# Weighted sum of a third: three visits of two key chunks in place of six visits of one

### What does this kernel compute?

```python
content = jnp.einsum('bhnd,bhmd->bhnm', q + u_bias[None, :, None, :], k)
pos_score = jnp.einsum('bhnd,mhd->bhnm', q + v_bias[None, :, None, :], p)
pos_score = relative_shift(pos_score)
attn = jax.nn.softmax((pos_score + content) * scale, axis=-1)
out = jnp.einsum('bhnm,bhmd->bhnd', attn, v).transpose(0, 2, 1, 3).reshape(B, N, C)
```

### What does the change do?

A visit takes two consecutive key chunks, eight matmuls; the visits stand in slots 3, 5 and 7 of each eight, and slots 2, 4 and 6 have none. The matmuls, their order and their waits are the same.

```diff
-PV_FROM = 2
+PV_FROM = 3
+VISIT = 2
...
-            def weigh(b, m, j):
+            def weigh(b, m, j0):
...
-                if j == 0:
+                if j0 == 0:
                     pe.wait_ge(expd, count(b, SLOTS_B, THIRD * (m + 1)))
...
-                for hh in range(GROUP):
-                    last = pe.matmul(ps_out[hh * VW:(hh + 1) * VW, 0:cols_], v_ones[u % UNITS][:, j, hh, :],
-                                     probs_t[m % 2][0:TP, hh, j, 0:cols_], start=(j == 0), stop=(j == TILES - 1))
-                if j == TILES - 1:
+                for j in range(j0, j0 + VISIT):
+                    for hh in range(GROUP):
+                        last = pe.matmul(ps_out[hh * VW:(hh + 1) * VW, 0:cols_], v_ones[u % UNITS][:, j, hh, :],
+                                         probs_t[m % 2][0:TP, hh, j, 0:cols_], start=(j == 0), stop=(j == TILES - 1))
+                if j0 + VISIT == TILES:
                     last.then_inc(weighed, 1)
...
-                j = n % THIRD - PV_FROM
-                if 0 <= j < TILES and exists(b, n - THIRD, SLOTS_B):
-                    weigh(b, n // THIRD - 1, j)
+                j0 = n % THIRD - PV_FROM
+                if j0 >= 0 and j0 % VISIT == 0 and exists(b, n - THIRD, SLOTS_B):
+                    weigh(b, n // THIRD - 1, j0)
```

### Where does the old version spend its time?

How to read it: one execution, slowest core, us unless ns; L and a number is a source line. 1 busy time by engine, 2 the same in 40 slices (tenths; PEclk the granted TensorE clock), 3 DMA queues, 4 the chain that set the end, 5 groups by cost and what they waited for, 6 DMA issues and landing times.

```text
span 957.5 us, 20725 instructions
## 1 busy us (share of the span) xinstructions
PE 852.1 (89%) x7026; PEld 542.4 (57%) x7026; DVE 727.0 (76%) x1395; ACT 690.7 (72%) x992; POOL 260.7 (27%) x207
## 2 busy tenths in 40 slices
PE   3559899999999999999999999999999989999844
PEld 2325555665656656665666556565656546565533
DVE  4228778888788978888788879888787876889651
ACT  2457777887878787887878787787878786885521
POOL 6524013422135212532135212522131210102021
PEclk9669999999999999999999999999999999999995
DMA  4599999999899988999899988999899988998100
GB/s 126 129 343 374 379 363 286 378 386 352 271 366 357 377 297 288 376 362 344 270 368 366 371 289 301 351 363 342 269 368 360 349 286 258 389 368 317 49 17 15
DMA packets 131966, 292.50 MB, mean 305 GB/s; under 512 B 17290, under 2 KB 37368, under 8 KB 131888
## 3 DMA queue, kind: packets, MB, share of 16 engines
q1 hardware_dynamic: 75312, 150.73, 47.6%
q10 hardware_dynamic: 49152, 130.70, 36.3%
q0 software_dynamic: 7424, 9.97, 3.5%
HBM read 139.12 MB, written 133.58 MB: 285 GB/s over the span
## 4 chain that ended last, share of the span: by engine, by line
PE 61%; DVE 13%; ACT 8%; DMA 7%; issue 6%; POOL 1%; SPq 1%; ACTq 1%; DVEq 0%; POOLq 0%
PE ps_turn L733 17%; PE ps_out L748 12%; PE ps_key L721 10%; PE ps_pos L709 8%; DVE s_shifted L1209 7%; DMA s_shifted<-scratch_raw 3%; ACT s_raw L939 3%; PE ps_side L685 2%; DMA scratch_raw<-s_raw 2%; PE ps_side L638 2%; PE ps_side L695 2%; DVE s_shifted L1213 2%; PE ps_side L645 1%; PE ps_side L656 1%; ACT s_probs_t L959 1%
## 5 line engine op out<-in xcount | busy, mean ns | idle before, releaser
L1209 DVE CUSTOM_DVE_ANT_0 s_shifted<-ps_key,s_shifted 128x708 f32<-128x708 f32 (+1 forms) x384 | 342.5, 892 | 133.5 <-PE ps_key L721 124.5
L959 ACT ACTIVATE s_probs_t<-ps_turn 118x768 f32<-118x768 f32 (+1 forms) x384 | 292.2, 761 | 94.4 <-PE ps_turn L733 86.7
L939 ACT ACTIVATE s_raw<-ps_pos 128x708 f32<-128x708 f32 (+1 forms) x375 | 285.8, 762 | 68.2 <-PE ps_pos L709 61.3
L733 PE MATMUL ps_turn<-s_ident,s_shifted 128*118 128x128 f32 (+1 forms) x2304 | 300.4, 267 | 14.0 <-ACT s_probs_t L959 11.1
L733 PEld LDWEIGHTS ps_turn<-s_ident,s_shifted 128*118 128x118 f32 (+1 forms) x2304 | 256.4, 137 | 55.8 <-issue 23.0
L1213 DVE TENSOR_SCALAR s_shifted<-s_shifted,s_top 128x708 f32<-128x708 f32 (+1 forms) x384 | 270.7, 705 | 13.7
L721 PE MATMUL ps_key<-s_k_pack,s_q_pack 96*128 96x354 bf16 (+1 forms) x768 | 182.5, 319 | 17.2 <-DVE s_top L1209 15.0
L709 PE MATMUL ps_pos<-s_pos_pack,s_q_pack 99*128 99x354 bf16 (+1 forms) x750 | 180.6, 322 | 19.2 <-ACT s_raw L939 12.9
L748 PE MATMUL ps_out<-s_probs_t,s_v_ones 118*32 118x256 f32 (+1 forms) x2304 | 174.9, 377 | 0.6 <-ACT s_probs_t L959 0.6
L721 PEld LDWEIGHTS ps_key<-s_k_pack,s_q_pack 96*128 96x128 bf16 (+1 forms) x768 | 68.6, 101 | 84.7 <-DVE s_top L1209 50.5
L709 PEld LDWEIGHTS ps_pos<-s_pos_pack,s_q_pack 99*128 99x128 bf16 (+1 forms) x750 | 60.1, 103 | 98.7 <-issue 56.0
(11 more groups left out here) (157 smaller groups left out, 664.6 us busy)
## 6 DMA issues: line engine op xcount, KB each, us to landing
scratch_raw<-s_raw ACTq DMA_DIRECT2D x160, 709.0 KB, 8.0
s_shifted<-scratch_raw SPq DMA_DIRECT2D x160, 708.0 KB, 8.5
scratch_raw<-s_raw ACTq DMA_DIRECT2D x32, 443.1 KB, 6.3
s_shifted<-scratch_raw SPq DMA_DIRECT2D x32, 442.5 KB, 5.6
s_k_pack<-s_parts SPq DMA_DIRECT2D x96, 88.5 KB, 3.3
s_patches<-patches POOLq DMA_DIRECT2D x8, 588.0 KB, 7.3
s_q_pack<-s_parts SPq DMA_DIRECT2D x96, 48.0 KB, 3.9
s_q_pack<-s_parts SPq DMA_DIRECT2D x96, 40.5 KB, 5.6
```

Of the source, the lines that this page charges most:

```text
L733: last = pe.transpose(tiles3(ps_turn, ROWS)[0:TP, j // 3, j % 3, 0:rows], shifted[n // GROUP % SHIFT_RING][0:rows, hh, j * TP:(j + 1) * TP ...
L939: act.activation(raw[w % RAW_RING][0:rows, hh, 1:SEQ + 1].rearrange("p (a n) -> p a n", a=2), bank[0:rows, :, 0:HALF], ACT.Copy).then_inc( ...
L959: act.activation(probs_t[m % 2][0:TP, hh, :, at:at + rows].rearrange("p (a b) n -> p a b n", a=2), tiles3(ps_turn, ROWS)[0:TP, :, :, 0:row ...
L1209: dve.tensor_tensor_reduce(out=both, in0=ps_key[0:rows, :, 0:HALF], in1=both, scale=1.0, scalar=-3.0e38, op0=ALU.add, op1=ALU.max, accum_o ...
```

### What were the times without the change?

| what | value |
|---|---|
| median of 3 runs (lowest, highest) | 963.15 us (961.7, 966.69) |
| profiled execution: time, span | 959.43 us, 957.5 us |
| busy: TensorE, its weight loads | 852.1 us (89%), 542.4 us (57%) |
| busy: VectorE, ScalarE | 727.0 us (76%), 690.7 us (72%) |
| the two large DMA queues, share of 16 engines' span | 47.6% and 36.3% |
| `ps_out` matmuls, L748 | 174.9 us, 2304 records |
| TensorE idle before `ps_key`, `ps_pos`, `ps_turn` | 17.2, 19.2, 14.0 us |

### What did the forecast say?

TensorE, 89% busy in the steady part, was taken to bound the kernel. Net 34 - 16 - 6 - 2, about 10 us faster: 953 us, range 935 to 972, with chances of 0.58 faster, 0.2 within 0.5%, 0.22 slower.

### What happened to the run time?

New time over old: 1.0038, so close to no change.

| | before | after |
|---|---|---|
| median of 20 runs (lowest, highest) | 962.27 us (958.45, 967.97) | 966.56 us (963.51, 969.58) |
| ratio, 95% interval | | 1.0038 [1.0025, 1.0052] |
| profiled execution: time, span | 959.43 us, 957.5 us | 966.49 us, 964.5 us |

The kernel became 4.3 us slower, 0.4%, and the interval excludes equality. The two profiled executions lie 7.0 us apart, more than the medians; what follows says where the excess lies.

A forecast was written before the change was run, and what follows sets the result against it.

The forecast's parts named there:

- What merging saves: TensorE's visits: a merged one takes about 1.0 us for two of 0.57, one 0.10 entry goes; about 34 us saved.
- What is given back: Losses set against TensorE's saving: 16 us in slots without side job, 6 for short side jobs and side work, 2 more.
- the five: Slots per image losing their visit and having no side job: 0.4 us lost each, 5 x 8 x 0.4 = 16 us.
- all others: Short slots with short side jobs, or VectorE's and ScalarE's own side work: 6 us lost.
- fuller memory queues: DMA queues, about 84% of the span for the two large ones, can take a little more: 2 us lost.
- TensorE sets the pace: Steady part: TensorE is 89% busy, VectorE and ScalarE mostly wait for it, so a visit's TensorE cost lies on the path.
- The strongest way to the other side: Long slots starve VectorE and ScalarE, most of 144 shortened ones stall TensorE: 50 us against 34, about 979; slower: chance 0.22.

### Why was the prediction wrong?

**What merging saves: right.** I said that a merged visit would take about 1.0 us in place of two of 0.57, that an entry of 0.10 would go as well, and that this makes 34 us of TensorE's work over the kernel. It takes 1.00, and in the six steady of the eight images TensorE's work fell by 29 us.

**What is given back: the step that failed.** Of the 18 slots per image that lose their visit (the short slots) I let only the five wait that have no side job of a neighbouring image either, 0.4 us each, 16 us in all, and gave 6 us to all others. The price for the five was about right: they should have become 3.35 us shorter per image (5 x 0.67) and became 1.11 shorter, a loss of 0.45 each. The other 13 were mis-sized: they should have become 8.7 us shorter and became 3.9 shorter, a loss of 4.8 us per image, 38 us if all eight images lose alike, where I had 6. A side job on TensorE seemed to fill the slot; I didn't ask what the same slot asks of VectorE and ScalarE. Slots 22 and 30 have a side job on TensorE and are as long after as before (2.6 and 3.1 us). The 2 us that I put down for fuller memory queues show nowhere: with half of the memory traffic left out neither kernel was faster.

**"TensorE sets the pace": right only on average.** It was 89% busy, but a slot is set by the slowest of three engines that hand over single buffers. A visit in a slot that VectorE fills, such as slot 18 (2.63 us with its visit and without), was free. The change took visits out of such slots too, and doubled them in the next ones, where TensorE mostly pays: the doubled slots grew by 5.24 us per image, the others shrank by 5.03. That exchange is the main cause of the measured outcome: TensorE's work down by 29 us in six images, its waiting up by 27.

This was tested, not only argued. With half of VectorE's sum, half of the exponentials and half of the memory traffic left out of both kernels, the merged visits are faster, 921.4 us against 931.3. With half of the traffic alone left out of both they stay slower, 969.4 against 963.7, so full memory queues are not the reason. With only the two engines' work halved the merged visits were hardly ahead, 927.1 against 928.8. The queues, then 99% busy, seem to be a part of that: halving the traffic too brought the merged visits down to 921.4, and the single ones not. A lower granted clock, 0.953 against 0.959, may be another; no run separates them.

**Why slower and not even.** The steady images come out even, 644.7 and 644.4 us for six. The last image takes 101.2 us in place of 98.5, and 102.5 in place of 99.2 in the pair with half the traffic. Much of that is lost where TensorE's clock is low: up to slot 36 the last image is 1.3 us behind (0.4 in the other pair), and in slots 36 to 39 it loses 1.3 more (3.0). There TensorE waits for the exponentials, and then the granted clock stood at 0.50, the lower level of 1.2 GHz, for 6.8 us (10.2) in place of 3.4. In the two pairs with halved work, where the clock was low for equally long in both kernels (not at all, or 3.4 us), these four slots lose 0.3 and 0.1 us. With the last image alone set back to single visits its trace shows 98.7 us and 3.4 us of low clock, and the kernel took 964.5 us, 1.0027 [1.0001, 1.0054] of the time before. That the merged visits lengthen the low stretch is read from six traces, not tested by itself, and the clock isn't all of it: among runs with a mean granted clock of 0.952 to 0.956 the kernel before took 961.8 us (18 runs of the later rounds) and the changed one 964.6 (nine runs), still 2.8 us more. Where these lie stays open, since they are as small as the scatter of single traces.

**The strongest way to the other side** was named as the alternation that stalls TensorE in most shortened slots, at 0.35 us each 50 us against 34 saved. The mechanism was the right one, and so was the price: 7.0 us lost in 18 slots, 0.39 each. What it left out is that the long slots hide old waits (they grew by 5.24 us an image, not by 7.7), so that the kernel ended 4 us on the slow side, not 16.

The Trainium skill, "TensorEngine Tiling (Array Packing)", section "Tiling Modes", says that changing the tiling mode drains TensorE. The trace fits that, though it shows no drain as such: the visits, whose matmuls write bands of 32 partitions, start 0.75 us after the transposes begin, a side job 0.65.

### What carries over to other kernels?

Before work is bunched on the busiest engine, ask slot by slot what ends the slot: where another engine fills it, the work there is free, and moving it to a slot that the busy engine fills makes it cost. With the single buffers of this kernel an even spread of the work was worth about as much as the 29 us that bunching saved; compare the start-to-start time of two hand-overs in a slot without the work with the sum of the engine's own durations. And when a limit is taken away to test a theory, look whether the next one (here perhaps the DMA engines, at 0.97) stands right behind it, and compare the granted clocks of the two runs before their times.

### What did the runs show of the hardware?

- Bands of 32 partitions pipeline across chunks: sixteen records of 256 columns take 1.00 us until the next matmul, eight take 0.57, so a further chunk costs 0.43.
- The granted clock scattered between executions of one kernel, and the time with it: of the 20 runs of the changed kernel, the seven with the shortest times (963.5 to 965.0 us) had a mean of 0.953 to 0.958, the five with the longest (968.3 to 969.6) 0.944 to 0.948.
- The granted clock was lower with merged visits in each pair: 0.9505 (20 runs) against 0.9526 (32 runs of the kernel before, in the later rounds), 0.947 against 0.952 with half of the memory traffic (ten runs each), 0.953 against 0.959 with half of the sum and the exponentials, and 0.954 against 0.956 with all three halved (four runs each). The last of these is also the pair in which merging gained most, so the clock doesn't decide that one.
- Where the clock falls near the end, it shows in single lines. In the changed kernel's trace TensorE was 1.25 and 1.27 us busy in the two stretches of 2 us from 914 to 918; the clock fell in the second of them to 0.50, the lower of its two levels (1.2 GHz), and the 48 records of the last third took 4.15 us in place of 2.20 in the kernel before. Timeline of TensorE, then a stretch of 2 us (us; busy us of TensorE, its weight loads, VectorE, ScalarE and GpSimd; granted clock, DMA share, GB/s):

```profile
923.35 4.15 PE L750 MATMUL ps_out<-s_probs_t,s_v_ones 118*32 118x196 f32 x48 [0.60 <-ACT s_probs_t L961]
```

```profile
924.00:926.00 2.00, 2.00 (x32) 1.22 (x28) 0.00 (x0) 0.00 (x0) 0.00 (x0) 0.50 0.03 8
```

From the last sum to the end this trace took 46.6 us, that of the kernel before 43.4; these 3.2 us are as much as the 2.7 by which the two profiled executions lie further apart than the medians. A long end is no sign of the change: with half the traffic that stretch took 47.0 us with the schedule of before and 44.7 with the merged visits.
